# Spectral layer of a conv and attention kernel: half a DFT matrix, first weights on a second queue, second weights in halves

## The chip, the cores and the metric

The kernel runs on all eight cores of one Trainium2 chip. Each core takes one image of 16 x 16 positions with 96 channels through the whole network, with no exchange between cores. The metric is the device time of one execution in microseconds, that of the slowest core.

## What is computed

Four blocks follow each other; the change lies in the first part of the first. Cut to that:

```python
# x: (8, 16, 16, 96), one image per core
xn = layernorm(x, norm1_w, norm1_b)
xf = rfft2(xn, axes=(1, 2), norm='ortho')              # 16 x 9 = 144 positions
xf = xf.reshape(B, 16, 9, 8, 12)                       # 8 channel blocks of 12
o1 = einsum('bhwni,hwnio->bhwno', xf, w1c) + b1c       # complex weights per position
o1 = complex(relu(o1.real), relu(o1.imag))
xs = irfft2(o1.reshape(B, 16, 9, 96), s=(16, 16), norm='ortho')
x  = xs + x + mlp(layernorm(xs))
# then a 3x3 depthwise conv block with two-way decays and an MLP,
# attention with a binarized feed-forward, attention with a mixture of experts
```

## The kernel before

The program is written by hand: each engine has its own list of instructions, and semaphores order them. Nothing is looped over tiles; the 256 positions of the image are two halves of 128 partitions, and the order within an engine is the order of the text.

**Loading.** SP issues all large loads on one queue in a fixed order: the image X, the DFT matrix with some small constants (`pack["dft"]`), the first spectral weights `w0` in two halves, the second `w1` whole, the third `w2` in two halves, then the packs of the later stages (L321 to L332). ScalarE issues one small load, the taps of the later convolution (L825).

**DFT.** VectorE and GpSimd normalize the two halves of X into `normed` (`norm`, L965; the reciprocal root is GpSimd's, L1371). TensorE first runs `START_WAIT` warm products of no use to the result (`keep_warm`, L346), waits for the matrix and both halves of `normed`, and then makes the real and the imaginary part of the spectrum, each as a sum over two halves, with 144 columns per product (L413 to L417):

```python
for ri in (0, 1):
    for h in range(HALVES):
        ins = mm(psum[0:C, DFT_BANK + ri, 0:POS], normed[:, h, :], dft[:, h, POS * ri:POS * ri + POS],
                 start=(h == 0), stop=(h == HALVES - 1))
    ins.then_inc(dft_filled, 1)
```

Half h of the positions is image rows 8h to 8h + 7. Shifting an image by 8 rows multiplies its spectrum at vertical frequency k by (-1)^k, so the second half of the matrix is the first with the odd rows of the spectrum negated.

**Weights.** The 12 outputs of a channel block are made in three loads of four (`LOADS`, `CHUNK_O`), each split into two and two (`SPLIT`). VectorE multiplies the real spectrum with the weights (`by_real`, L1048) and the second two outputs with the imaginary one (`by_imag`, L1054); GpSimd multiplies the first two with the imaginary one (L1406), from a copy that ScalarE makes (`spectrum_im`, L840). TensorE sums over the 12 channels of each block (`re_sums`, L435, for the real products; `im_sums`, L442, for the imaginary), ScalarE copies the sums out (`copy_sums`, L845), TensorE turns them (`turn_sums`, L450), ScalarE and VectorE apply the ReLU (L850, L1075), and TensorE makes the inverse DFT (L494).

**Taps.** Between these TensorE combines the convolution's taps (`combined_taps`, L425) from a split of the taps in three bfloat16 parts. ScalarE makes the high part (L831), VectorE the remainder (L1030), ScalarE the middle part (L838), VectorE the low part (L1035). In ScalarE's list the middle part stands behind the wait for the DFT matrix and the bias of the spectrum's constant term (`dc`, L835). In VectorE's list the low part stands ahead of the real spectrum's scaling (L1041). `DFT_WAIT` further warm products stand between taps and first sums.

Of the kernel before, what the change touches and what calls it, by code (L numbers as in the profile page):

```python
# [18 lines left out]
ACT = mybir.ActivationFunctionType  # L19
# [3 lines left out]
HH, WW, C = 16, 16, 96  # L23
P = 128
TOK = HH * WW
HALVES = TOK // P
# [4 lines left out]
WF = WW // 2 + 1  # L31
POS = HH * WF
# [5 lines left out]
CHUNK_O = 4  # L38
LOADS = BS // CHUNK_O
SPLIT = CHUNK_O // 2  # L40

INNER = 2 * C
PIECES = 4
# [13 lines left out]
UP_FIRST, UP_REST = (0, 1), (2,)  # L57

WARM = 64
START_WAIT, DFT_WAIT = 10, 4  # L60


QG = 5
# [24 lines left out]
QKV_W = 2 * NH * STRIP + C  # L88

PACKS = {  # L90
    "dft": {"dft": HALVES * 2 * POS, "n1_g": 1, "n1_b": 1, "combine": 3 * PIECES},
    "w0": {"spec_w": 2 * CHUNK_O * POS, "block": STRIP, "minus_block": STRIP},
    "w1": {"spec_w": 2 * CHUNK_O * POS},
    "w2": {"spec_w": 2 * CHUNK_O * POS},
# [25 lines left out]
def build_program(nc):  # L120
    dram_in = lambda name, shape: nc.dram_tensor(name, shape, F32, kind="ExternalInput").ap()
    x_d = dram_in("x", (P, HALVES * C))
    pack_d = {n: dram_in(f"pack_{n}", (PACK_ROWS[n], spots(w)[1])) for n, w in PACKS.items()}
# [3 lines left out]
    with ctx:  # L127
# [3 lines left out]
        def sem(name):  # L131
            return ctx.enter_context(nc.semaphore(name))

        psum = ctx.enter_context(nc.psum_tensor("psum", [P, 8, 512], F32))
# [3 lines left out]
        pack = {n: sb(f"pack_{n}_sb", [PACK_ROWS[n], spots(w)[1]]) for n, w in PACKS.items()}  # L138

        def part(n, name, rows=P):  # L140
            lo, hi = spots(PACKS[n])[0][name]
            return pack[n][0:rows, lo:hi]

        dft = part("dft", "dft").rearrange("p (h n) -> p h n", h=HALVES)
        spec_w = [part(f"w{i}", "spec_w", WROWS).rearrange("p (o s) -> p o s", s=POS) for i in range(LOADS)]
        block, minus_block = part("w0", "block", WROWS), part("w0", "minus_block", C)
        taps = part("taps", "taps", TAP_ROWS)
# [62 lines left out]
        idle = sb("idle", [P, 2])  # L210


        x_loaded, w0_first, w0_last, w2_first, w2_last = (sem(n) for n in ("x_loaded", "w0_first", "w0_last", "w2_first", "w2_last"))
        pack_loaded = {n: sem(f"pack_{n}_loaded") for n in PACKS}
        stored = sem("stored")

# [101 lines left out]

        block_ctx = ctx.enter_context(nc.Block())

        @block_ctx.sync  # L321
        def _(sp):
            sp.dma_start(X[:, :, :].rearrange("p h c -> p (h c)"), x_d).then_inc(x_loaded, 16)
            sp.dma_start(pack["dft"][:, :], pack_d["dft"]).then_inc(pack_loaded["dft"], 16)
            halfway = 2 * SPLIT * POS
            sp.dma_start(pack["w0"][:, 0:halfway], pack_d["w0"][:, 0:halfway]).then_inc(w0_first, 16)
            sp.dma_start(pack["w0"][:, halfway:], pack_d["w0"][:, halfway:]).then_inc(w0_last, 16)
            sp.dma_start(pack["w1"][:, :], pack_d["w1"]).then_inc(pack_loaded["w1"], 16)
            sp.dma_start(pack["w2"][:, 0:halfway], pack_d["w2"][:, 0:halfway]).then_inc(w2_first, 16)
            sp.dma_start(pack["w2"][:, halfway:], pack_d["w2"][:, halfway:]).then_inc(w2_last, 16)  # L330
            for name in ("in", "l0", "m0", "l1", "l2", "l3"):
                sp.dma_start(pack[name][:, :], pack_d[name]).then_inc(pack_loaded[name], 16)  # L332

            for t in range(HALVES):
                sp.wait_ge(e_added, HALVES * (NE - 1) + t + 1)
                sp.dma_start(out_d[:, C * t:C * t + C], X[:, t, :]).then_inc(stored, 16)
            sp.wait_ge(stored, 16 * HALVES)

        @block_ctx.tensor
        def _(pe):  # L340
# [70 lines left out]
            pe.wait_ge(pack_loaded["dft"], 16)  # L411
            pe.wait_ge(normed_ready, HALVES)
            for ri in (0, 1):  # L413
                for h in range(HALVES):
                    ins = mm(psum[0:C, DFT_BANK + ri, 0:POS], normed[:, h, :], dft[:, h, POS * ri:POS * ri + POS],
                             start=(h == 0), stop=(h == HALVES - 1))
                ins.then_inc(dft_filled, 1)  # L417

            strip = lambda j: slice(STRIP * j, STRIP * j + STRIP)

# [9 lines left out]
            def re_sums(i, first, last, piece):  # L430

                pe.wait_ge(by_re_ready, piece)
                for j in range(first, last):
                    o = 2 * (CHUNK_O * i + j)
                    mm(psum[strip(j), SPEC_BANK + i, 0:2 * POS], block,  # L435
                       by_re[:, o:o + 2, :].rearrange("p r s -> p (r s)"), start=True, stop=False)

            def im_sums(i, first, last):

                for r in range(2):  # L440
                    for j in range(first, last):
                        ins = mm(psum[strip(j), SPEC_BANK + i, POS * r:POS * r + POS], block[0:C] if r else minus_block,  # L442
                                 by_im[:, 2 * (CHUNK_O * i + j) + 1 - r, :], start=False, stop=bool(r))
                return ins
# [24 lines left out]
            pe.wait_ge(ident_ready, 1)  # L469
            turn_sums(0)  # L470
            combined_taps(5)
            re_sums(1, 0, CHUNK_O, 3)
            pe.wait_ge(by_im_pool, 2)
            im_sums(1, 0, SPLIT)
            pe.wait_ge(by_im_dve, 2)
            im_sums(1, SPLIT, CHUNK_O).then_inc(spec_filled, 1)
            re_sums(2, 0, SPLIT, 4)
            re_sums(2, SPLIT, CHUNK_O, 5)
            pe.wait_ge(by_im_pool, 3)
            im_sums(2, 0, SPLIT)  # L480
            pe.wait_ge(by_im_pool, 4)
            im_sums(2, SPLIT, SPLIT + 1)
            pe.wait_ge(by_im_dve, 3)
# [310 lines left out]
        def _(act):  # L794
# [28 lines left out]
                                         bias=mlp[m][1][:, k:k + 1]).then_inc(hidden_ready, 1)  # L823

            act.dma_start(pack["taps"][:, :], pack_d["taps"]).then_inc(pack_loaded["taps"], 16)  # L825
            act.wait_ge(idle_ready, 1)
            load_table(ACT.Gelu)
            part_rows = lambda n: slice(STRIP * n, STRIP * n + TAP_ROWS)
            act.wait_ge(pack_loaded["taps"], 16)
            act.wait_ge(taps_zero, 1)  # L830
            nc.scalar.activation(tap_parts[part_rows(0), :], taps, ACT.Copy).then_inc(tap_high, 1)  # L831
            act.wait_ge(pack_loaded["dft"], 16)
            act.wait_ge(dc_zero, 1)

            nc.scalar.activation(dc[:, 0:1], part("dft", "n1_b", C), ACT.Copy, scale=float(TOK) ** 0.5).then_inc(dc_ready, 1)  # L835

            act.wait_ge(tap_rest_ready, 1)
            nc.scalar.activation(tap_parts[part_rows(1), :], tap_rest[:, :], ACT.Copy).then_inc(tap_middle, 1)  # L838
            act.wait_ge(dft_filled, 2)
            nc.scalar.activation(spectrum_im[:, :], psum[0:C, DFT_BANK + 1, 0:POS], ACT.Copy,  # L840
                                 scale=part("dft", "n1_g", C)).then_inc(spectrum_act, 1)
# [122 lines left out]
        def _(dve):  # L964
# [80 lines left out]
            def by_real(i, first, last):  # L1045

                weights, rows, (_, n, width) = weight_rows(i, first, last)
                nc.vector.tensor_tensor(by_re[:, rows, :], weights, psum[0:WROWS, DFT_BANK, 0:POS].unsqueeze(1).broadcast_to(  # L1048
                    [WROWS, n, width]), ALU.mult).then_inc(by_re_ready, 1)
# [12 lines left out]
            by_real(0, SPLIT, CHUNK_O)  # L1062
            dve.wait_ge(spectrum_act, 1)
            by_imag(0, SPLIT)
            dve.wait_ge(pack_loaded["w1"], 16)
            by_real(1, 0, CHUNK_O)
            by_imag(1, SPLIT)
            dve.wait_ge(w2_first, 16)
            by_real(2, 0, SPLIT)
# [296 lines left out]
        def _(pool):  # L1366
# [32 lines left out]
            pool.wait_ge(pack_loaded["dft"], 16)  # L1399
            nc.gpsimd.tensor_copy(combine[:, :], part("dft", "combine", PART_ROWS)).then_inc(combine_ready, 1)  # L1400
            pool.wait_ge(spectrum_act, 1)
            for i, first, last, loaded in ((0, 0, SPLIT, w0_first), (1, 0, SPLIT, pack_loaded["w1"]),
                                           (2, 0, SPLIT, w2_first), (2, SPLIT, SPLIT + 1, w2_last)):
                pool.wait_ge(loaded, 16)
                weights, rows, shape = weight_rows(i, first, last)
                nc.gpsimd.tensor_tensor(by_im[:, rows, :], weights[0:C],  # L1406
                                        spectrum_im[:, :].unsqueeze(1).broadcast_to(shape), ALU.mult
                                        ).then_inc(by_im_pool, 1)
# [49 lines left out]
def constants():  # L1458

    y, x = np.divmod(np.arange(TOK), WW)  # L1460
    kh, kw = np.divmod(np.arange(POS), WF)
    angle = 2 * np.pi * (np.outer(y, kh) / HH + np.outer(x, kw) / WW)
    norm = TOK ** -0.5
    dft = np.concatenate([np.cos(angle), -np.sin(angle)], 1) * norm
    twice = np.where((kw == 0) | (kw == WW // 2), 1.0, 2.0)
    idft = np.stack([np.cos(angle) * twice * norm, -np.sin(angle) * twice * norm], 0).transpose(0, 2, 1)
    near = lambda d: 0.25 * 0.4 * 0.6 ** np.abs(d) * np.where(d == 0, 2.0, 1.0)
    dy, dx = y[:, None] - y[None, :], x[:, None] - x[None, :]
    mixer = np.eye(TOK) + near(dx) * (dy == 0) + near(dy) * (dx == 0)
    block = np.pad(np.repeat(np.eye(NB), BS, axis=0), ((0, 0), (0, STRIP - NB)))  # L1470
    block = np.concatenate([block, np.eye(NB, STRIP)], 0)
    combine = np.pad(np.kron([[1, 1, 1, 0], [0, 1, -1, 0], [0, 1, 1, 1]], np.eye(3)), ((0, STRIP - TAP_ROWS), (0, 0)))
    i, j = np.divmod(np.arange(NE * NE), NE)
    f = lambda v: np.ascontiguousarray(v, dtype=np.float32)
    return {
        "dft": {"dft": f(dft.reshape(HALVES, P, 2 * POS).transpose(1, 0, 2).reshape(P, -1)),
                "combine": f(np.tile(combine, (3, 1)))},
        "w0": {"block": f(block), "minus_block": f(-block)},
        "l0": {"idft": f(idft.reshape(PG, KP, TOK).transpose(1, 0, 2).reshape(KP, -1))},
        "l1": {"centre": f(np.eye(C) - 1 / C), "mix": f(mixer.reshape(P, HALVES, TOK).reshape(P, -1))},  # L1480
        "l3": {"rank": f(np.tile(np.concatenate([j < i, j > i])[None, :], (P, 1)))},
    }
# [71 lines left out]
```

## Time and profile before

| what | us |
|---|---|
| median of 3 runs (range) | 97.56 (97.17 to 100.71) |
| the profiled execution | 96.95 |
| span of its slowest core (first to last instruction) | 95.2 |
| spans of all eight cores | 94.5 to 95.2 |
| TensorE busy, share of the span | 82.9, 87% |
| VectorE / ScalarE / GpSimd busy | 61.0 / 43.9 / 25.5 |

The profile is that of the slowest core; the rows further down that are of another core say so. Times in the rows count from the span's start. A busy TensorE is not one at its peak, as products are pipelined and their ends modelled. Idle time of an engine costs nothing where another one sets the end.

### The profile page before, as it was taken

The page shows a single profiled execution, that of the slowest core. Times are in us where ns is not written, and L with a number is a line of the kernel's source. Part 1 is how long each engine was busy: PE and PEld are TensorE (multiplying, and loading weights), DVE is VectorE, ACT ScalarE, POOL GpSimd, SP SyncE. Part 2 cuts the span into 40 slices and gives each one's busy share as a digit, 9 for nine tenths or more (in the row PEclk, how much of TensorE's full clock was granted, in tenths as well). Part 3 has the DMA queues.
Part 4 walks back from the last instruction along what each step waited for, and adds up shares of the span by engine and source line. Part 5 has one row for each costly group of instructions (what it writes and reads, how often), then busy time and mean ns, then how long its engine had stood idle before and what let it go on. Part 6 is the DMA issues. An engine that isn't in the chain of part 4 may idle for free.

```text
span 95.2 us, 1739 instructions; the slowest of 8 cores (94.5 to 95.2 us)
## 1 busy us (share of the span) xinstructions
PE 82.9 (87%) x604; PEld 58.7 (62%) x604; DVE 61.0 (64%) x210; ACT 43.9 (46%) x135; POOL 25.5 (27%) x56
## 2 busy tenths in 40 slices
PE   5939989999999998999789889799697896899990
PEld 2335546769379883876466458363564644899990
DVE  3349594685784568544898376838469946495751
ACT  4327431115521032582599560346429958396410
POOL 7145499450730044040002040000600113043000
PEclk9999999999999999999999999999999999999999
DMA  1979999996000000000000000000000000000001
GB/s 37 127 233 263 261 354 390 390 298 261 19 3 0 0 0 0 7 0 0 0 3 0 7 0 0 0 0 0 3 3 7 0 0 0 0 0 0 0 7 41
DMA packets 2052, 6.46 MB, mean 68 GB/s; under 512 B 490, under 2 KB 755, under 8 KB 1915
## 3 DMA queue, kind: packets, MB, share of 16 engines
q1 hardware_dynamic: 2025, 6.34, 22.1%
q8 instruction: 5, 0.08, 0.4%
q14 instruction: 4, 0.03, 0.1%
q10 hardware_dynamic: 18, 0.01, 0.0%
HBM read 6.25 MB, written 0.10 MB: 67 GB/s over the span
## 4 chain that ended last, share of the span: by engine, by line
PE 54%; ACT 16%; DVE 12%; DMA 9%; issue 3%; SPq 2%; POOL 2%; DVEq 0%; POOLq 0%; ACTq 0%
ACT probs L917 10%; DMA pack_w_sb<-pack_w 9%; PE psum L784 6%; PE psum L517 4%; PE psum L775 4%; PE psum L396 3%; PE psum L404 3%; ACT L812 3%; PE psum L636 2%; PE psum L346 2%; PE psum L603 2%; PE psum L435 2%; DVE normed L983 2%; PE psum L532 2%; PE psum L494 2%
## 5 line engine op out<-in xcount | busy, mean ns | idle before, releaser
L1371 POOL TENSOR_TENSOR rstd<-moments,exponent 128x1 f32<-128x1 f32 x18 | 9.9, 559 | 35.0 <-DVE moments L1177 14.4
L346 PE MATMUL psum<-warm 128*64 128x512 bf16 x37 | 11.7, 430 | 1.0 <-POOL warm L1382 1.0
L917 ACT ACTIVATE probs<-psum,nmax 128x128 f32<-128x128 f32 (+1 forms) x24 | 9.8, 429 | 4.2 <-DVE nmax L1206 4.2
L346 PEld LDWEIGHTS psum<-warm 128*64 128x64 bf16 x37 | 3.8, 121 | 6.5 <-issue 3.7
L1206 DVE TENSOR_REDUCE nmax<-psum 128x1 f32<-128x128 f32 (+1 forms) x24 | 6.7, 350 | 1.6 <-PE psum L603 1.6
L812 ACT ACT_TABLE_LOAD x5 | 6.4, 1283 | 1.5 <-PEq L1549 1.4
L627 PE MATMUL psum<-ident,probs 128*128 128x128 f32 x36 | 5.9, 288 | 0.8 <-ACT probs L917 0.5
L784 PEld LDWEIGHTS psum<-pack_l_sb,hidden 128*128 128x128 f32 x48 | 5.8, 192 | 0.2
L1406 POOL TENSOR_TENSOR by_im<-pack_w_sb,spectrum_im 96x576 f32<-96x576 f32 (+1 forms) x4 | 5.0, 1256 | 3.2 <-DMA pack_w_sb<-pack_w 1.6
L784 PE MATMUL psum<-pack_l_sb,hidden 128*128 128x96 f32 x48 | 5.8, 273 | 0.0
L1440 POOL COPY rec_wide<-rec 128x64 f32<-128x64 f32 (+1 forms) x6 | 1.4, 254 | 16.3 <-DVE rec L1219 16.3
L603 PE MATMUL psum<-qk_t 32*128 32x128 f32 (+1 forms) x48 | 4.2, 365 | 1.6 <-DVE qk_t L1199 1.3
L627 PEld LDWEIGHTS psum<-ident,probs 128*128 128x128 f32 x36 | 3.8, 140 | 2.8 <-ACT probs L917 1.9
L1213 DVE COPY probs_t<-psum 128x384 f32<-128x384 f32 x10 | 5.1, 542 | 0.6 <-PE psum L627 0.6
L917 ACT ACTIVATION_READ_ACCUMULATOR probs<-psum,nmax 128x1 f32 x24 | 5.1, 214 | 0.0
L1048 DVE TENSOR_TENSOR by_re<-pack_w_sb,psum 104x576 f32<-104x576 f32 (+1 forms) x5 | 4.2, 869 | 1.2 <-DMA pack_w_sb<-pack_w 1.1
L960 ACT ACTIVATE hidden<-psum,pack_l_sb 128x256 f32<-128x256 f32 x9 | 3.9, 471 | 2.2 <-PE psum L775 2.2
L775 PE MATMUL psum<-normed_t,pack_l_sb 96*128 96x256 f32 x18 | 4.5, 387 | 0.0
L517 PE MATMUL psum<-tap_w,pieces 97*128 97x192 f32 x24 | 4.2, 330 | 0.0
L603 PEld LDWEIGHTS psum<-qk_t 32*128 32x128 f32 x48 | 2.3, 183 | 3.0 <-DVE qk_t L1199 2.1
L517 PEld LDWEIGHTS psum<-tap_w,pieces 97*128 97x128 f32 x24 | 3.9, 190 | 0.4 <-issue 0.4
L935 ACT ACTIVATE qh<-qy,qscale 128x128 f32<-128x128 f32 (+1 forms) x4 | 1.7, 457 | 4.1 <-DVE qscale L1248 4.1
(221 smaller groups left out, 183.5 us busy)
## 6 DMA issues: line engine op xcount, KB each, us to landing
pack_l_sb<-pack_l SPq DMA_DIRECT2D x1, 1898.0 KB, 17.5
pack_l_sb<-pack_l SPq DMA_DIRECT2D x1, 837.5 KB, 10.9
pack_w_sb<-pack_w SPq DMA_DIRECT2D x3, 234.0 KB
pack_l_sb<-pack_l SPq DMA_DIRECT2D x1, 674.5 KB, 12.9
pack_w_sb<-pack_w SPq DMA_DIRECT2D x1, 468.0 KB
pack_l_sb<-pack_l SPq DMA_DIRECT2D x1, 385.0 KB, 9.2
pack_m_sb<-pack_m SPq DMA_DIRECT2D x1, 337.5 KB, 9.2
pack_dft_sb<-pack_dft SPq DMA_DIRECT2D x1, 295.0 KB, 4.9
```

The source lines that it names most:

```text
L346: mm(psum[0:WARM, bank, :], warm[:, :], warm[:, :].unsqueeze(1).broadcast_to([P, 512 // WARM, WARM]), start=True, stop=True)
L517: ins = mm(psum[:, PIECE_BANKS[k], 0:INNER], pieces[:, k, dy:dy + HH, :].rearrange("p y x -> p (y x)"), tap_w[:, k, dy, :], start=(dy == 0 ...
L603: ins = mm(psum[:, SCORE_BANKS[h], cols], qk_t[rows, u, 0, half(part_of)], qk_t[rows, u, 1, moving], start=False, stop=(part_of > 0))
L627: ins = nc.tensor.transpose(psum[:, PROBS_TURN[h], half(n)], probs[:, h, half(n)], ident)
L775: mm(psum[:, eup_bank(n), 0:TOK], e_w1[:, e, half(k)], normed_t[:, :], start=True, stop=True).then_inc(eup_filled, 1)
L784: ins = mm(psum[:, edown_bank(e, t), 0:C], hidden[:, e, k, half(t)], e_w2[:, e, k, :], start=(k == 0), stop=(k == HT - 1))
L812: nc.scalar.activation(idle[:, 1:2], idle[:, 0:1], f)
L917: ins = nc.scalar.activation(probs[:, h, cols], psum[:, SCORE_BANKS[h], cols], ACT.Exp, bias=nmax[:, t, h:h + 1], accum_out=prob_sums[:, t ...
L1206: ins = nc.vector.tensor_reduce(nmax[:, t, h:h + 1], psum[:, SCORE_BANKS[h], cols], AX.X, ALU.max, negate=True)
L1213: nc.vector.tensor_copy(probs_t[:, h, :], psum[:, PROBS_TURN[h], 0:BLOCKS]).then_inc(probs_dve, 1)
L1371: nc.gpsimd.tensor_tensor(rstd[:, l, t:t + 1], moments[:, l, t, 1:2], exponent[:, t:t + 1], ALU.pow).then_inc(rstd_ready, 1)
L1406: nc.gpsimd.tensor_tensor(by_im[:, rows, :], weights[0:C], spectrum_im[:, :].unsqueeze(1).broadcast_to(shape), ALU.mult).then_inc(by_im_po ...
```

## The change

The DFT matrix is loaded for the first half of the positions only. The products of the second half use it directly for even rows of the spectrum, and a negated copy `dft_minus` for odd rows, made by ScalarE (128 x 144 values) when the matrix has landed. The first half of `w0` is issued by ScalarE behind the taps; SP's queue no longer has it. `w1` is loaded in two halves with a semaphore each. ScalarE makes the middle part of the taps ahead of its wait for the matrix. TensorE's sums of the third load are reordered, and there is one warm product less at the start.

```diff
-START_WAIT, DFT_WAIT = 10, 4
+START_WAIT, DFT_WAIT = 9, 4
-    "dft": {"dft": HALVES * 2 * POS, "n1_g": 1, "n1_b": 1, "combine": 3 * PIECES},
+    "dft": {"dft": 2 * POS, "n1_g": 1, "n1_b": 1, "combine": 3 * PIECES},
-        dft = part("dft", "dft").rearrange("p (h n) -> p h n", h=HALVES)
+        dft = part("dft", "dft").rearrange("p (r k w) -> p r k w", r=2, w=WF)
+        dft_minus = sb("dft_minus", [P, 2, HH // 2, WF])
...
+        halfway = 2 * SPLIT * POS
         def _(sp):
             sp.dma_start(X[:, :, :].rearrange("p h c -> p (h c)"), x_d).then_inc(x_loaded, 16)
             sp.dma_start(pack["dft"][:, :], pack_d["dft"]).then_inc(pack_loaded["dft"], 16)
-            halfway = 2 * SPLIT * POS
-            sp.dma_start(pack["w0"][:, 0:halfway], pack_d["w0"][:, 0:halfway]).then_inc(w0_first, 16)
             sp.dma_start(pack["w0"][:, halfway:], pack_d["w0"][:, halfway:]).then_inc(w0_last, 16)
-            sp.dma_start(pack["w1"][:, :], pack_d["w1"]).then_inc(pack_loaded["w1"], 16)
+            sp.dma_start(pack["w1"][:, 0:halfway], pack_d["w1"][:, 0:halfway]).then_inc(w1_first, 16)
+            sp.dma_start(pack["w1"][:, halfway:], pack_d["w1"][:, halfway:]).then_inc(w1_last, 16)
...
             for ri in (0, 1):
-                for h in range(HALVES):
-                    ins = mm(psum[0:C, DFT_BANK + ri, 0:POS], normed[:, h, :], dft[:, h, POS * ri:POS * ri + POS],
-                             start=(h == 0), stop=(h == HALVES - 1))
-                ins.then_inc(dft_filled, 1)
+                spectrum = psum[0:C, DFT_BANK + ri, 0:POS].rearrange("p (k w) -> p k w", w=WF)
+                mm(spectrum, normed[:, 0, :], dft[:, ri, :, :], start=True, stop=False)
+                mm(spectrum[:, 0:HH:2, :], normed[:, 1, :], dft[:, ri, 0:HH:2, :], start=False, stop=False)
+                pe.wait_ge(dft_minus_ready, 1)
+                mm(spectrum[:, 1:HH:2, :], normed[:, 1, :], dft_minus[:, ri, :, :], start=False, stop=True
+                   ).then_inc(dft_filled, 1)
...
-            re_sums(1, 0, CHUNK_O, 3)
+            re_sums(1, 0, CHUNK_O, 4)
...
-            re_sums(2, 0, SPLIT, 4)
-            re_sums(2, SPLIT, CHUNK_O, 5)
+            re_sums(2, 0, SPLIT, 5)
             pe.wait_ge(by_im_pool, 3)
             im_sums(2, 0, SPLIT)
+            re_sums(2, SPLIT, CHUNK_O, 6)
             pe.wait_ge(by_im_pool, 4)
...
             act.dma_start(pack["taps"][:, :], pack_d["taps"]).then_inc(pack_loaded["taps"], 16)
+            act.dma_start(pack["w0"][:, 0:halfway], pack_d["w0"][:, 0:halfway]).then_inc(w0_first, 16)
...
             nc.scalar.activation(tap_parts[part_rows(0), :], taps, ACT.Copy).then_inc(tap_high, 1)
-            act.wait_ge(pack_loaded["dft"], 16)
-            act.wait_ge(dc_zero, 1)
-
-            nc.scalar.activation(dc[:, 0:1], part("dft", "n1_b", C), ACT.Copy, scale=float(TOK) ** 0.5).then_inc(dc_ready, 1)
-
             act.wait_ge(tap_rest_ready, 1)
             nc.scalar.activation(tap_parts[part_rows(1), :], tap_rest[:, :], ACT.Copy).then_inc(tap_middle, 1)
+            act.wait_ge(pack_loaded["dft"], 16)
+            nc.scalar.activation(dft_minus[:, :, :, :], dft[:, :, 1:HH:2, :], ACT.Copy, scale=-1.0).then_inc(dft_minus_ready, 1)
+            act.wait_ge(dc_zero, 1)
+
+            nc.scalar.activation(dc[:, 0:1], part("dft", "n1_b", C), ACT.Copy, scale=float(TOK) ** 0.5).then_inc(dc_ready, 1)
...
-            dve.wait_ge(pack_loaded["w1"], 16)
-            by_real(1, 0, CHUNK_O)
+            dve.wait_ge(w1_first, 16)
+            by_real(1, 0, SPLIT)
+            dve.wait_ge(w1_last, 16)
+            by_real(1, SPLIT, CHUNK_O)
...
-            for i, first, last, loaded in ((0, 0, SPLIT, w0_first), (1, 0, SPLIT, pack_loaded["w1"]),
+            for i, first, last, loaded in ((0, 0, SPLIT, w0_first), (1, 0, SPLIT, w1_first),
```

## Rows read from the trace of the kernel before

**Rows 1.** Spans and granted clock of the cores: the slowest core.

```profile
core 1: 95.2 us, clock 1.000
```

**Rows 2.** Chain of waits of core 1 (start us, length us, what): links before 18 us.

```profile
2.69 8.17 DMA pack_w_sb<-pack_w
10.89 1.37 DVE by_re L1048
...
12.30 0.69 PE psum L435 x8
...
17.11 1.56 PE psum L494 x12
```

**Rows 3.** List of waits to 18 us: waiter, releaser: total us, times, longest.

```profile
DVE by_re L1048 <- DMA pack_w_sb<-pack_w: 1.1, 1, 1.1
...
PE psum L435 <- DVE by_re L1048: 0.5, 1, 0.5
```

**Rows 4.** Timeline of TensorE, core 1 (start us, length us, instructions).

```profile
6.24 1.19 PE L415 MATMUL psum<-pack_dft_sb,normed 128*96 128x144 f32 x8 [1.58 <-DMA pack_dft_sb<-pack_dft]
7.34 0.83 PE L425 MATMUL psum<-tap_parts,combine 73*97 73x192 bf16 x8
...
9.20 0.69 PE L435 MATMUL psum<-by_re,pack_w_sb 104*32 104x288 f32 x8
...
14.35 0.44 PE L435 MATMUL psum<-by_re,pack_w_sb 104*32 104x288 f32 x2
...
15.47 0.53 PE L450 MATMUL psum<-ident,sums 128*96 128x128 f32 x3
```

**Rows 5.** Chain of waits of core 5: TensorE's sums of loads 0 and 1.

```profile
9.12 0.69 PE psum L435 x8
...
11.71 0.65 PE psum L435 x8
12.36 0.71 PE psum L442 x16
```

**Rows 6.** Timeline of VectorE, core 1.

```profile
5.76 0.33 DVE L983 TENSOR_SCALAR normed<-X,moments,rstd 128x96 f32<-128x96 f32 x1 [0.19 <-POOL rstd L1371]
...
8.97 0.80 DVE L1054 SCALAR_TENSOR_TENSOR by_im<-pack_w_sb,pack_dft_sb,psum 96x576 f32<-96x576 f32 x1
...
13.55 0.74 DVE L1048 TENSOR_TENSOR by_re<-pack_w_sb,psum 104x576 f32<-104x576 f32 x1
```

**Rows 7.** Timeline of ScalarE, its queue (ACTq) and GpSimd, core 1.

```profile
0.79 0.57 ACTq L825 DMA_DIRECT2D pack_taps_sb<-pack_taps  x1
...
6.38 0.36 ACT L838 ACTIVATE tap_parts<-tap_rest 9x192 bf16<-9x192 f32 x1
...
7.92 1.40 POOL L1406 TENSOR_TENSOR by_im<-pack_w_sb,spectrum_im 96x576 f32<-96x576 f32 x1 [1.55 <-ACT spectrum_im L840]
```

**Rows 8.** DMA issues: transfer, issuer, count, KB each, us from issue to landing.

```profile
pack_w_sb<-pack_w SPq DMA_DIRECT2D x3, 234.0 KB
...
pack_dft_sb<-pack_dft SPq DMA_DIRECT2D x1, 295.0 KB, 4.9
```

**Rows 9.** Stretches of core 1: length, engines' busy us, PEclk, DMA share, GB/s.

```profile
4.66:6.24 1.58, 0.00 (x1) 0.03 (x1) 0.77 (x3) 0.09 (x1) 1.12 (x3) 1.00 0.68 202
6.24:10.87 4.63, 4.59 (x47) 3.09 (x47) 2.86 (x5) 2.68 (x9) 1.53 (x2) 1.00 1.01 265
```

**Rows 10.** Timeline of core 2: second normed half and DFT.

```profile
4.71 0.33 DVE L983 TENSOR_SCALAR normed<-X,moments,rstd 128x96 f32<-128x96 f32 x1 [0.20 <-POOL rstd L1371]
...
5.91 1.59 PE L415 MATMUL psum<-pack_dft_sb,normed 128*96 128x144 f32 x8 [0.44 <-DMA pack_dft_sb<-pack_dft]
```

**Rows 11.** Weight loads of the first warm products: core 1, then core 2.

```profile
3.56 0.62 PEld L346 LDWEIGHTS psum<-warm 128*64 128x64 bf16 x3 [0.25 <-issue]
...
3.98 0.18 PEld L346 LDWEIGHTS psum<-warm 128*64 128x64 bf16 x1 [0.25 <-issue]
4.41 0.18 PEld L346 LDWEIGHTS psum<-warm 128*64 128x64 bf16 x1 [0.25 <-issue]
```

More of the change, by code:

```diff
@@ L210, in build_program @@
         idle = sb("idle", [P, 2])
-        x_loaded, w0_first, w0_last, w2_first, w2_last = (sem(n) for n in ("x_loaded", "w0_first", "w0_last", "w2_first", "w2_last"))
+        x_loaded, w0_first, w0_last, w1_first, w1_last, w2_first, w2_last = (
+            sem(n) for n in ("x_loaded", "w0_first", "w0_last", "w1_first", "w1_last", "w2_first", "w2_last"))
+        dft_minus_ready = sem("dft_minus_ready")
         pack_loaded = {n: sem(f"pack_{n}_loaded") for n in PACKS}
@@ L831, in _ @@
             nc.scalar.activation(tap_parts[part_rows(0), :], taps, ACT.Copy).then_inc(tap_high, 1)
+            act.wait_ge(tap_rest_ready, 1)
+            nc.scalar.activation(tap_parts[part_rows(1), :], tap_rest[:, :], ACT.Copy).then_inc(tap_middle, 1)
             act.wait_ge(pack_loaded["dft"], 16)
+            nc.scalar.activation(dft_minus[:, :, :, :], dft[:, :, 1:HH:2, :], ACT.Copy, scale=-1.0).then_inc(dft_minus_ready, 1)
             act.wait_ge(dc_zero, 1)
             nc.scalar.activation(dc[:, 0:1], part("dft", "n1_b", C), ACT.Copy, scale=float(TOK) ** 0.5).then_inc(dc_ready, 1)
-            act.wait_ge(tap_rest_ready, 1)
-            nc.scalar.activation(tap_parts[part_rows(1), :], tap_rest[:, :], ACT.Copy).then_inc(tap_middle, 1)
             act.wait_ge(dft_filled, 2)
@@ L1475, in constants @@
     return {
-        "dft": {"dft": f(dft.reshape(HALVES, P, 2 * POS).transpose(1, 0, 2).reshape(P, -1)),
+        "dft": {"dft": f(dft[0:P]),
                 "combine": f(np.tile(combine, (3, 1)))},
```

## The prediction

> **What bounds the kernel now.** The spans of the eight cores come first: the slowest takes 95.2 us [rows 1], and the profiled execution took 96.95 us, so 1.75 us lie outside the span. The cores exchange nothing, so whichever is last sets the time. Next is the chain of waits on that core. Its first long link is a transfer of spectral weights; the first product that needs them starts at 10.89, and the inverse DFT starts at 17.11 [rows 2]. The change touches nothing after that, so the remaining 78.1 us stay as they are and I sum only the time up to 17.11.
>
> The list of waits and TensorE's timeline say who is idle before it. TensorE waits 1.6 us for the DFT matrix [rows 4]. VectorE waits 1.1 us for the second weights, and TensorE in turn 0.5 us for VectorE [rows 3]. TensorE's timeline then cuts the stretch into parts: DFT from 6.24 to 7.34 (1.10), taps and warm products to 9.20 (1.86), the first sums to 12.30 (3.10), sums one and two to 15.47 (3.17), turning and ReLU to 17.11 (1.64), together 10.87 us [rows 2, 4]. Core 5 shows how much of this is waiting: there the first sums start at 9.12 and the second at 11.71, 2.59 us, with TensorE's links back to back [rows 5]. So 0.51 of the 3.10 is the wait.
>
> The 3.17 can be checked too. One load's products take 0.69 us (real, core 1) and 0.71 us (imaginary, core 5) [rows 2, 5]; two loads are 2.80. The other 0.37 is a wait on VectorE: its last real product runs from 13.55 to 14.29, and TensorE takes it up at 14.35 [rows 4, 6].
>
> **The DFT matrix, halved.** The pack shrinks from 590 to 302 columns, from 295 KB to 151 KB [rows 8]. TensorE pays for it: per part (real, imaginary) one 144-column and two 72-column products replace two of 144. Each product is two passes in the trace (eight passes for four products), so eight become twelve. Are 72-column passes cheaper? Eight passes of 144 columns fill 1.10 us, 0.14 each; twelve of 96 columns take 1.56, 0.13 each [rows 2, 4]. The columns hardly count, so I price four extra passes at 0.13: **+0.52 us**. The lower bound, if half the columns cost half the time, is 0.
>
> The odd rows also wait for ScalarE's negated copy. It starts when the matrix lands; the nearest row is a ScalarE copy of 192 columns, 0.36 us [rows 7], so some 0.42 with start and signal. TensorE gets there after four passes, 0.52. The wait costs 0; if ScalarE were still busy with the taps then, it would cost up to another 0.36. Behind it on TensorE stand the imaginary part, the taps and all sums, so each 0.1 of it would reach the end. The dc bias, now behind the copy, is ready about 0.65 after landing; VectorE needs it only once the real spectrum is filled, about 1.0.
>
> **When the DFT can start (unknown).** It needs the matrix and both normed halves. On core 1 the second half is finished at 6.09, on core 2 at 5.04 [rows 6, 10], so without the matrix the start would be between 5.1 and 6.1. The matrix is 144 KB smaller: at the 202 GB/s of 4.66 to 6.24 [rows 9] that is 0.73 us. But ScalarE's queue now carries 234 KB of weights at the same time. If the two queues share evenly, 151 KB of weights pass before the matrix is complete, 302 instead of 295 KB; if all 234 pass, 385. That is 0.03 to 0.45 us later. SP issues the matrix at about 1.2; ScalarE issues the weights only behind the taps, whose issue takes 0.57 [rows 7], so at about 1.4: the matrix has a small lead. From 0.73 earlier to 0.45 later I take **-0.15 us**; the bound downward is -1.1, where normed alone decides.
>
> The trace has no row with two large transfers in flight on two queues; its one transfer of ScalarE is the small taps load. The Trainium skill (DMA: Bandwidth & Descriptors, Issuing engines are not separate DMA queues) says that DMAs of different issuing engines run on the same 16 engines and interleave, so that a second queue saves only issue time. No run here shows it so far; by it the term would be +0.03 to +0.45 instead of -0.15.
>
> **Weights earlier.** Ahead of the second weights 144 KB fewer are moved: at 265 GB/s [rows 9], 0.56 us, so the whole lands at 10.3 instead of 10.87, and its first half of 234 KB another 0.90 us before, at 9.4. VectorE then has no long wait: by_imag of the first load ends at 9.77 before and near 9.8 now, the two real halves run at 9.8 and 10.5, and its last real product, with the same work between as before, ends near 13.2 instead of 14.29 [rows 6]. TensorE, by the sum, wants the second sums at 6.24 - 0.15 + 1.62 + 1.86 + 2.59 = 12.2, when they have been there since 11.2. The wait goes: **-0.51 us**.
>
> GpSimd's first product starts 0.5 later with the imaginary spectrum (7.92 before [rows 7]), at 8.3, and of its four products of 1.40 (the last is half as large) the third ends at 12.5. TensorE needs that at about 13.9. It is hidden, with 1.4 us of cover.
>
> **Order of the last sums.** The first half's imaginary products of load 2 move ahead of the second half's real ones. TensorE now wants that last real product near 14.3; with VectorE done at 13.2 the wait of 0.37 goes: **-0.37 us**. If the weights were not earlier, the reorder alone would still fill most of it.
>
> **Taps, queue and warm product.** The new issue on ScalarE, at 0.57, delays its table load and the first tap part to about 3.7. VectorE's remainder of the taps needs that; it stands before the first normalizing operation, which waits for GpSimd's rstd and starts at about 4.2 on an early core (its second at 4.71 [rows 10]). It fits with about 0.1 to spare: 0, at worst +0.2 on such a core. The last tap part leaves the path behind the matrix; it hid behind the DFT anyway: 0. SP issues as many transfers as before (one less, one split), so the later packs keep their time; the last half of the first weights moves up. The warm product taken out at the start lies in front of TensorE's 1.6 us of waiting: 0.
>
> **Sum.** +0.52 - 0.15 - 0.51 - 0.37 = -0.51 us on 96.95: 96.44 in the profile's terms. The runs shown begin at 97.17 and have their median at 97.56, so the profile lies 0.2 to 0.6 below a run. With 0.22 on top I forecast **96.7 us**.
>
> **Rivals.** *The second queue takes back what the half matrix saved* (0.24): the matrix lands 0.45 later, the other terms stay: +0.52 + 0.45 - 0.88 = +0.09, 97.3 us. For it speaks that 234 KB are asked for before the matrix is in; against it the matrix's lead. *The start is free* (0.20): the matrix is no longer last, the DFT starts where normed allows, 5.2; -1.04 and -0.36 make 95.8, and with cheap 72-column passes 95.3. Core 2's 5.04 [rows 10] speaks for it, core 1's 6.09 [rows 6] against.
>
> *A core stays at the lower clock* (0.06), the rival on the other side. Core 1's last three warm weight loads fit into 0.62 us, while core 2's still come every 0.43 us at 4.41 and its DFT takes 1.59 against 1.19 us [rows 4, 10, 11]; 512 columns in 0.43 us are 1.2 GHz. The clock rises somewhere in this stretch, by core. With one warm product less, a core whose rise comes late may get it only after the first sums: the 2.96 us from 6.24 to 9.20 then last nearly twice as long and the whole is near 99.5. It decides where products are still at 1.2 GHz after 8 us. Against it: the DFT follows within two microseconds. My forecast keeps 0.50.
>
> **Chances and range.** 2% of 97.56 is about what a measurement of this kernel can tell from no change: 95.6 and 99.5. Nearly everything lies between. Faster takes the lower part of the free start, 0.06; slower most of the clock case, 0.05; within, 0.89. The range is from 95.7 (free start) to 97.9 (late matrix, and the spread of 0.6 of the runs).
>
> **What would show it.** TensorE's DFT has twelve passes and takes about 1.6 us; more means that it waited for the copy. Its start against 6.24 decides between forecast, first and second rival. VectorE's wait for spectral weights should be under 0.3, and TensorE's for by_re gone. DFT start to inverse DFT should be 10.5 instead of 10.87. I am wrong if VectorE waits for the first weights on ScalarE's queue, if the copy is late, or if a later stage gives the gain back.

## The result, and the profile after

The changed kernel takes **99.3 us** (median of 4 runs, 98.99 to 99.86). The kernel before, on the same chip, took 98.19 (4 runs, 97.17 to 100.71); in the three later comparisons its medians were 97.26, 97.18 and 97.14. The ratio is 1.0203, with a 95% interval from 1.0149 to 1.0258: a loss, though whether it exceeds 2% is unclear. Ratios leave out runs in which a whole die was slow and runs more than 1.5% above the fastest of the same kernel, while medians and ranges take all. The forecast was 96.7 with a range to 97.9. The profiled execution took 99.14 us, with 97.4 in the span: again about 1.7 outside it.

The first view is the spans of the cores of the changed kernel (core, span, mean granted clock).

```profile
core 0: 93.4 us, clock 1.000
core 1: 96.1 us, clock 0.997
core 2: 96.1 us, clock 0.982
core 3: 94.0 us, clock 1.000
core 4: 97.4 us, clock 1.000
core 5: 93.4 us, clock 1.000
core 6: 94.3 us, clock 1.000
core 7: 97.1 us, clock 1.000
```

The eight have split. Before, all cores took 94.5 to 95.2, the slowest in [rows 1]. Now four are quicker than any of these (93.4 to 94.3), four slower (96.1 to 97.4), and the slowest sets the time. So two questions: what did the quick ones gain, and what happened to the others?

The chain of waits of the slowest core, 4, answers to [rows 2] (start us, length us, what).

```profile
1.23 5.28 DMA pack_dft_sb<-pack_dft
6.56 0.79 PE psum L419 x2
...
9.07 1.28 PE psum L431 x8
10.35 1.85 PE psum L350 x4
12.20 1.12 PE psum L441 x8
...
19.37 1.56 PE psum L500 x12
```

Before, the chain went through the transfer of the second weights and VectorE to the inverse DFT at 17.11. Now it goes through the DFT matrix and then through TensorE alone, to 19.37. No weights stand in it. From there to the end every core takes 78.0 to 78.2 us, in both kernels, so the whole difference arises before the inverse DFT.

TensorE's timeline answers to [rows 4]; here the quick core 0 (start us, length us, instructions; in brackets the idle time ahead and what ended it).

```profile
0.99 4.05 PE L350 MATMUL psum<-warm 128*64 128x512 bf16 x9 [0.99 <-POOL warm L1392]
5.45 0.46 PE L419 MATMUL psum<-pack_dft_sb,normed 128*96 128x144 f32 x2 [0.41 <-DVE normed L991]
5.75 0.32 PE L420 MATMUL psum<-pack_dft_sb,normed 128*96 128x72 f32 x2
5.90 0.33 PE L422 MATMUL psum<-dft_minus,normed 128*96 128x72 f32 x2
...
6.65 0.82 PE L431 MATMUL psum<-tap_parts,combine 73*97 73x192 bf16 x8
7.41 1.05 PE L350 MATMUL psum<-warm 128*64 128x512 bf16 x4
8.59 0.69 PE L441 MATMUL psum<-by_re,pack_w_sb 104*32 104x288 f32 x8
...
11.11 0.69 PE L441 MATMUL psum<-by_re,pack_w_sb 104*32 104x288 f32 x8
...
15.39 1.55 PE L500 MATMUL psum<-filtered,pack_l_sb 96*128 96x96 f32 x12
```

The same view of core 4:

```profile
0.99 4.05 PE L350 MATMUL psum<-warm 128*64 128x512 bf16 x9 [0.99 <-POOL warm L1392]
6.56 0.79 PE L419 MATMUL psum<-pack_dft_sb,normed 128*96 128x144 f32 x2 [1.51 <-DMA pack_dft_sb<-pack_dft]
...
8.86 1.49 PE L431 MATMUL psum<-tap_parts,combine 73*97 73x192 bf16 x8
10.28 1.92 PE L350 MATMUL psum<-warm 128*64 128x512 bf16 x4
12.13 1.19 PE L441 MATMUL psum<-by_re,pack_w_sb 104*32 104x288 f32 x8
...
15.10 0.69 PE L441 MATMUL psum<-by_re,pack_w_sb 104*32 104x288 f32 x8
...
19.37 1.55 PE L500 MATMUL psum<-filtered,pack_l_sb 96*128 96x96 f32 x12
```

The same instructions last almost twice as long: four warm products of 512 columns take 1.92 us on core 4 and 1.05 on core 0, the first real sums 1.19 and 0.69. That is 1.2 GHz against 2.4, up to about 13 us; the next real sums, at 15.10, take 0.69 on both. Part by part, core 0 then core 4: DFT 1.20 and 2.30, taps and warm products 1.94 and 3.27, first sums 2.52 and 2.97, the rest to the inverse DFT 4.28 and 4.27. Together 9.94 and 12.81. The difference, **2.87 us**, is what the lower clock costs core 4; 1.11 more come from its later start (6.56 against 5.45). The sum, 3.98, is the distance between the spans (97.4 and 93.4).

Which cores are slow? Those whose matrix came late. On cores 1, 2, 4 and 7 TensorE stood still for 1.4 to 1.8 us between the nine warm products (end 5.04) and the DFT (start 6.42 to 6.86); on the other four for 0.4 to 1.1 (start 5.45 to 5.97). On cores 1, 4 and 7 every product through the DFT lasts as at 1.2 GHz, and no earlier rise is recorded; core 2 is different. Its clock records themselves show a fall. The windows view of core 2 after has the length, each engine's busy time (TensorE, its weight loads, VectorE, ScalarE, GpSimd), granted clock, DMA share and GB/s of a stretch.

```profile
5.00:8.30 3.30, 1.49 (x16) 1.45 (x16) 1.15 (x4) 0.44 (x3) 0.19 (x1) 1.00 0.90 251
8.40:11.70 3.30, 3.30 (x19) 1.46 (x18) 3.30 (x6) 1.77 (x5) 2.77 (x2) 0.50 1.01 258
11.80:18.00 6.20, 6.03 (x83) 3.60 (x77) 2.91 (x6) 2.60 (x7) 4.92 (x4) 1.00 1.06 367
```

Here the DFT still ran at 2.4 GHz (6.86 to 8.08), but the granted clock then fell to half and stayed there until about 11.8, while TensorE was busy throughout; the fall came after the 1.8 us of idle time ahead of the DFT. (On core 4 the view reads 1.00 in the same stretch, as it does before the first record of a change; there the durations tell the clock.)

VectorE on core 0 answers to [rows 3] and [rows 6], which are of core 1 before:

```profile
6.95 1.49 DVE L1056 TENSOR_TENSOR by_re<-pack_w_sb,psum 104x576 f32<-104x576 f32 x2 [0.21 <-DMA pack_w_sb<-pack_w]
...
11.14 1.44 DVE L1056 TENSOR_TENSOR by_re<-pack_w_sb,psum 104x576 f32<-104x576 f32 x2
```

The wait of 1.1 us for the second weights is gone; what is left is 0.21 ahead of the first load. Its last real product ends at 12.58 instead of 14.29.

### The profile page after: what moved, and what is told of

It is laid out like the page before. It is cut to its first block, busy times and chain, and to the rows that moved or that the text cites. A ratio compares the mean times of both kernels' runs of the same rounds, so it can differ in the third digit from the quotient of the medians.

```text
span 97.4 us, 1747 instructions; the slowest of 8 cores (93.4 to 97.4 us)
## 1 busy us (share of the span) xinstructions
PE 85.7 (88%) x607; PEld 60.6 (62%) x607; DVE 60.1 (62%) x211; ACT 44.1 (45%) x136; POOL 25.5 (26%) x56
## 4 chain that ended last, share of the span: by engine, by line
PE 61%; ACT 16%; DVE 10%; DMA 5%; issue 3%; POOL 2%; SPq 0%; DVEq 0%; POOLq 0%; ACTq 0%
ACT probs L925 10%; PE psum L790 5%; DMA pack_dft_sb<-pack_dft 5%; PE psum L350 4%; PE psum L523 4%; PE psum L781 4%; PE psum L400 3%; PE psum L408 3%; ACT L818 3%; PE psum L441 2%; PE psum L642 2%; PE psum L609 2%; PE psum L448 2%; DVE normed L991 2%; PE psum L431 2%
## 5 line engine op out<-in xcount | busy, mean ns | idle before, releaser
L350 PE MATMUL psum<-warm 128*64 128x512 bf16 x36 | 13.0, 479 | 1.0 <-POOL warm L1392 1.0
L1056 DVE TENSOR_TENSOR by_re<-pack_w_sb,psum 104x576 f32<-104x576 f32 x6 | 4.2, 746 | 0.0
```

The source lines that it names most:

```text
L350: mm(psum[0:WARM, bank, :], warm[:, :], warm[:, :].unsqueeze(1).broadcast_to([P, 512 // WARM, WARM]), start=True, stop=True)
```

## The experiments

My theory, called the idle time below: the second queue delays the matrix, and with nine warm products TensorE then stands still, by which some cores run the DFT and what follows at 1.2 GHz. Its rivals: the missing warm product alone does it, or the smaller matrix, the copy or the halves cost the time. Below, "late" counts the core spans above 95.9 us among all executions; the changed kernel has 11 in 32. The kernel before has 6 in 488, counted in its 61 executions in which every core's mean granted clock is above 0.9 (in all 65, 19 in 520).

**Ten warm products again (e1).** The changed kernel with

```diff
-START_WAIT, DFT_WAIT = 9, 4
+START_WAIT, DFT_WAIT = 10, 4
```

> The changed kernel with ten warm products at the start again instead of nine. Theory 1 (the clock): the change loses its time on cores whose TensorE clock is still at 1.2 GHz when the DFT runs. If the missing warm product alone did that, the cores behave as before the change and the gain of the other parts appears: 96.0 to 97.0 us. Theory 2 (the late matrix): the weights on ScalarE's queue make the matrix late, TensorE stands idle from 5 to 6.5 us, and one warm product more can't bridge that: 98.3 to 99.3 us, with some cores still above 96 us of span.

Measured: 98.54 (96.23 to 99.37, 6 runs, no interval), 9 late spans in 48. The share is smaller than with nine (these are few executions), but five of the six runs are above 97.9: the missing product alone does not explain the loss.

**Fourteen (e2).** The changed kernel with

```diff
-START_WAIT, DFT_WAIT = 9, 4
+START_WAIT, DFT_WAIT = 14, 4
```

> The changed kernel with fourteen warm products at the start. At 1.2 GHz they last until about 7.0 us, at 2.4 GHz from 4 us on until about 5.5. Under both readings of the clock theory every core has its clock when the DFT or the taps run, and no core's span is above 95.5: 96.0 to 96.8 us. Against it, if the late matrix itself and not the clock costs the time: 99 us as in the changed kernel.

Measured: 96.61 (96.14 to 96.97), ratio to before 0.9933 [0.9910, 0.9956], no late span in 96 (highest 95.3). The whole loss is gone, and the half matrix, the copy and the halves are all still there: none of them costs the time by itself. In its profile the warm products reach up to the DFT on four cores; on the other four TensorE still stands idle for 0.3 to 0.7 us, and every core runs the DFT at 2.4 GHz.

**The kernel before with nine (e3).**

```diff
-START_WAIT, DFT_WAIT = 10, 4
+START_WAIT, DFT_WAIT = 9, 4
```

> The kernel before with nine warm products instead of ten, nothing else. Theory 1 in its narrow form (the missing product alone): cores that stay at 1.2 GHz appear here too, 98.5 to 100 us. If the second queue is needed for it as well: 97.2 to 98.0 us, as the kernel before.

Measured: 97.06 (96.91 to 98.23), ratio 1.0012 [0.9977, 1.0048], 4 late spans in 96: no difference in time. Its profile shows why, in TensorE's timeline of core 0:

```profile
6.05 2.23 PE L415 MATMUL psum<-pack_dft_sb,normed 128*96 128x144 f32 x8 [1.01 <-DMA pack_dft_sb<-pack_dft]
8.08 1.48 PE L425 MATMUL psum<-tap_parts,combine 73*97 73x192 bf16 x8
9.50 1.20 PE L346 MATMUL psum<-warm 128*64 128x512 bf16 x4
10.63 0.69 PE L435 MATMUL psum<-by_re,pack_w_sb 104*32 104x288 f32 x8
...
16.87 1.33 PE L494 MATMUL psum<-filtered,pack_l_sb 96*128 96x96 f32 x10
```

and of core 6, whose clock was in time:

```profile
6.00 1.22 PE L415 MATMUL psum<-pack_dft_sb,normed 128*96 128x144 f32 x8 [0.96 <-DMA pack_dft_sb<-pack_dft]
...
9.03 0.69 PE L435 MATMUL psum<-by_re,pack_w_sb 104*32 104x288 f32 x8
...
16.43 1.55 PE L494 MATMUL psum<-filtered,pack_l_sb 96*128 96x96 f32 x12
```

Core 0 ran the DFT at 1.2 GHz (2.23 us for 1.22), and taps and part of the warm products with it. Its first sums came 1.60 later than core 6's (10.63 against 9.03), yet its inverse DFT only 0.44. With nine products the kernel before meets the slow clock too, on three cores of this profile (0, 2 and 3); the waits behind the first sums, VectorE's for the second weights among them, had room for part of it. Core 2, whose inverse DFT came at 18.36, shows that this room is limited.

**The first half of the weights back on SP's queue (e4).** The changed kernel, with nine warm products, and

```diff
+            sp.dma_start(pack["w0"][:, 0:halfway], pack_d["w0"][:, 0:halfway]).then_inc(w0_first, 16)
             sp.dma_start(pack["w0"][:, halfway:], pack_d["w0"][:, halfway:]).then_inc(w0_last, 16)
...
-            act.dma_start(pack["w0"][:, 0:halfway], pack_d["w0"][:, 0:halfway]).then_inc(w0_first, 16)
```

> The changed kernel with the first half of the first weights back on SP's queue behind the DFT matrix, nine warm products. Theory 2: the matrix of half the size is alone on its way and lands some 0.7 us sooner than before the change, the DFT starts between 5.1 and 5.6 us on all cores soon after the warm products, the clock follows, and the time is 95.5 to 96.3 us. Theory 1 in its narrow form: nine warm products are too few here too, 98 us or more.

Measured: 97.05 (96.14 to 98.79), ratio 0.9943 [0.9906, 0.9979], 3 late spans in 96, each in a run of 98.0 or more. Neither time that I expected came. ScalarE's negated copy tells by when the matrix is in. Its line on core 4, first of the changed kernel, then of e4:

```profile
6.54 0.33 ACT L842 ACTIVATE dft_minus<-pack_dft_sb 128x144 f32<-128x144 f32 x1 [1.80 <-DMA pack_dft_sb<-pack_dft]
```

```profile
4.24 0.33 ACT L842 ACTIVATE dft_minus<-pack_dft_sb 128x144 f32<-128x144 f32 x1
```

Over the eight cores it starts at 4.41 to 6.84 in the changed kernel and at 4.13 to 5.10 in e4. Between the two profiles the queue alone delays the copy by up to 2.66 us (core 2: 6.84 for 4.18) and takes back what the half matrix had saved: the DFT starts at 6.13 in the mean (before 6.03), in e4 at 5.38. The Trainium skill (DMA: Bandwidth & Descriptors, Issuing engines are not separate DMA queues) says that transfers of different issuing engines share the same 16 engines and interleave; this pair of runs agrees, 4.13 to 5.10 against 4.41 to 6.84.

One core of e4's profile is still late. TensorE's timeline of core 5:

```profile
5.81 0.77 PE L420 MATMUL psum<-pack_dft_sb,normed 128*96 128x144 f32 x2 [0.77 <-DVE normed L991]
...
8.09 1.49 PE L432 MATMUL psum<-tap_parts,combine 73*97 73x192 bf16 x8
...
18.92 1.33 PE L501 MATMUL psum<-filtered,pack_l_sb 96*128 96x96 f32 x10
```

There normed, not the matrix, came last, so a late matrix is not needed. Five other cores of this profile (1, 2, 3, 4 and 6) also began the DFT at 1.2 GHz (1.40 to 1.97 us for 1.20), but TensorE had stood still for less than 0.4 us; they had 2.4 GHz from the taps on, and none is late.

**That kernel with eleven and with fourteen (e5, e6).** e4 with

```diff
-START_WAIT, DFT_WAIT = 9, 4
+START_WAIT, DFT_WAIT = 11, 4
```

> The changed kernel with the first half of the first weights back on SP's queue and eleven warm products instead of nine. There the matrix lands at 4.1 to 5.1 us and the DFT starts behind the normalizing, at 5.2 to 5.8. If the clock is the whole remaining loss, eleven products (until 5.9 us at 1.2 GHz) close the gap before the DFT, hardly a core misses its clock and the time is 95.6 to 96.4 us, below both kernels. If the late cores come from the other parts of the change, it stays at 97 us with single runs above 98.

Measured: **96.36** (96.13 to 96.5, 6 runs), ratio 0.9923 [0.9901, 0.9944], no late span in 48 (highest 94.7). It is quicker than both kernels, than the one before by 0.8%.

```diff
-START_WAIT, DFT_WAIT = 9, 4
+START_WAIT, DFT_WAIT = 14, 4
```

> The same queue order with fourteen warm products. The warm products then end between 5.8 and 7.2 us and hold the DFT back, whenever the matrix lands. If the second queue harms only through the late matrix and the gap in front of the DFT, this equals the kernel with the weights on ScalarE's queue and fourteen products: 96.4 to 96.8 us. If the second queue also costs or gains later (weights landing later or earlier), the two differ by 0.3 us or more.

Measured: 96.58 (96.5 to 96.77), ratio 0.9947 [0.9928, 0.9965], no late span in 64. It equals e2 (96.61), which differs only in the queue: with fourteen products the queue neither helps nor harms.

**The kernel before with fourteen (e7).**

```diff
-START_WAIT, DFT_WAIT = 10, 4
+START_WAIT, DFT_WAIT = 14, 4
```

> The kernel before with fourteen warm products, nothing else. Theory: before the change TensorE waits for the second weights until 10.9 us anyway, so a later but safe clock gains nothing: 97.0 to 97.5 us, with no runs above 98. Rival: the 0.65 us that the changed kernel gains with fourteen products are the warm products' own, and this kernel gains the same: 96.4 to 96.8 us.

Measured: 97.07 (96.75 to 97.63), ratio 1.0003 [0.9984, 1.0022], no late span in 96. Warm products alone gain nothing in the median: the waits of before hide the rest.

**Only the halves and the order of the sums (e8).** The kernel before, whole matrix, ten warm products, with the edit below (VectorE's and GpSimd's waits for the second weights, not shown, are split to match)

```diff
-            sp.dma_start(pack["w1"][:, :], pack_d["w1"]).then_inc(pack_loaded["w1"], 16)
+            sp.dma_start(pack["w1"][:, 0:halfway], pack_d["w1"][:, 0:halfway]).then_inc(w1_first, 16)
+            sp.dma_start(pack["w1"][:, halfway:], pack_d["w1"][:, halfway:]).then_inc(w1_last, 16)
...
-            re_sums(2, 0, SPLIT, 4)
-            re_sums(2, SPLIT, CHUNK_O, 5)
+            re_sums(2, 0, SPLIT, 5)
             pe.wait_ge(by_im_pool, 3)
             im_sums(2, 0, SPLIT)
+            re_sums(2, SPLIT, CHUNK_O, 6)
```

> The kernel before with only the second weights in two halves and the new order of the last sums; whole matrix, weights on SP's queue, old order of the taps, ten warm products. By the prediction's terms the wait of 0.37 us on the last real product goes and part of the 0.51 us on the second weights (their last half lands no earlier): 96.5 to 97.0 us. If the whole gain hangs on the smaller matrix: 97.2 us as before. Since TensorE then has less waiting in which a late clock can hide, single cores may stand further out than in the kernel before.

Measured: 97.17 (96.35 to 99.02), ratio 0.9989 [0.9958, 1.0020]. The median of all core spans falls from 94.9 to 94.3, but the runs spread upward, with 2 late spans in 96 (highest 97.2). The typical core gains 0.6 us; the slowest of eight gives it back. The time is that which I expected if the gain hung on the smaller matrix; e9 shows that it does not.

**The same with fourteen (e9).** e8 with

```diff
-START_WAIT, DFT_WAIT = 10, 4
+START_WAIT, DFT_WAIT = 14, 4
```

> The kernel before with the second weights in halves, the new order of the last sums and fourteen warm products. If the halves and the order bring their 0.5 us and only single late cores hid it with ten products, this is 96.4 to 96.8 us with no run above 97.2, as the whole change with fourteen. If the smaller matrix is needed for the gain: 97.0 to 97.2 us.

Measured: 96.62 (96.4 to 96.75), ratio 0.9944 [0.9930, 0.9957], no late span in 48. Two small edits with enough warm products bring what the whole change brings with fourteen (96.61). With the smaller matrix and eleven products e5 is 0.26 lower in the median, but the intervals of the two ratios overlap, so that a gain from the smaller matrix itself is not shown.

**An early matrix and six warm products (e10).** e4 with

```diff
-START_WAIT, DFT_WAIT = 9, 4
+START_WAIT, DFT_WAIT = 6, 4
```

> The changed kernel with the first weights back on SP's queue, so with an early matrix, and only six warm products, which end near 3.8 us, 1.5 us before the DFT. If TensorE's idle stretch in front of the DFT is the cause, whatever makes it, many cores now have no clock at the DFT and the time is 98.5 to 100 us, as in the changed kernel. If the second queue is the cause by itself, it stays at 97 us as with nine products on SP's queue.

Measured: 98.63 (98.14 to 100.84), ratio 1.0134 [1.0110, 1.0157], 18 late spans in 48. TensorE's timeline of its slowest core, 6:

```profile
5.73 0.77 PE L420 MATMUL psum<-pack_dft_sb,normed 128*96 128x144 f32 x2 [1.97 <-DVE normed L991]
...
8.01 1.49 PE L432 MATMUL psum<-tap_parts,combine 73*97 73x192 bf16 x8
9.43 1.92 PE L351 MATMUL psum<-warm 128*64 128x512 bf16 x4
...
15.54 1.19 PE L442 MATMUL psum<-by_re,pack_w_sb 104*32 104x288 f32 x8
...
21.09 1.10 PE L501 MATMUL psum<-filtered,pack_l_sb 96*128 96x96 f32 x8
```

No second queue and an early matrix, and still a loss like that of the changed kernel, made by fewer warm products and the longer idle time behind them; on this core the second sums too, at 15.54, run at 1.2 GHz. The same kernel with eleven (e5) has none of it. The theory of the idle time stands, but the profiles narrow it. In those of all thirteen kernels 16 of 104 cores ran their taps, or part of them, at 1.2 GHz. On each of these TensorE had stood still for 0.77 to 1.99 us ahead of the DFT. But 17 other cores with idle times in this range had the clock, as core 0 of the kernel before:

```profile
0.99 3.83 PE L346 MATMUL psum<-warm 128*64 128x512 bf16 x10 [0.99 <-POOL warm L1382]
6.38 1.22 PE L415 MATMUL psum<-pack_dft_sb,normed 128*96 128x144 f32 x8 [1.56 <-DMA pack_dft_sb<-pack_dft]
```

Its ten products took 3.83 us, where ten at 1.2 GHz take 4.47: the clock had risen within them. Of the 33 cores with that much idle time, 12 show such a rise, and 1 of them lost the clock again; of the 21 whose warm products all ran at 1.2 GHz, 15 ran the taps so. With ten products in the kernel before, the clock rose within them on seven of eight cores; with nine in the changed kernel, on two.

**Fewer warm products behind the DFT (e11).** e5 with

```diff
-START_WAIT, DFT_WAIT = 11, 4
+START_WAIT, DFT_WAIT = 11, 2
```

> The queue order on SP with eleven warm products at the start and two instead of four between the taps and the first sums (0.25 us each). TensorE's list is now what sets the end for most cores, so up to 0.5 us could go: 95.9 to 96.3 us. The first sums wait for VectorE's real products after 0.2 us of that already, which then is the bound: 96.2 to 96.4 us.

Measured: 96.24 (4 runs, 96.14 to 97.7), ratio 0.9904 [0.9889, 0.9918], no late span in 32, though the run of 97.7 has one just at the limit (95.9): the ratio is within the interval of e5. Two warm products less are worth little, since VectorE's real products then bound the first sums: TensorE waits 0.31 to 0.59 us for them on all eight cores. In e5's core 4 they already do, with four:

```profile
7.18 1.05 PE L351 MATMUL psum<-warm 128*64 128x512 bf16 x4
8.42 0.69 PE L442 MATMUL psum<-by_re,pack_w_sb 104*32 104x288 f32 x8 [0.19 <-DVE by_re L1056]
```

## Why the prediction was wrong, step by step

- **"The warm product taken out at the start lies in front of TensorE's 1.6 us of waiting: 0." This is the step that failed**, together with the next one. The product belongs to idle time, but on TensorE that idle time is not free: on four of eight cores the DFT or what follows ran at 1.2 GHz (2.87 us on core 4). e2, against the changed kernel, and e10, against e4, move the loss by the number of warm products alone. I summed one core's critical path, where the time is that of the slowest of eight.
- **When the DFT can start, -0.15.** Measured +0.10 in the mean (6.13 for 6.03), from -0.93 on core 0 to +0.95 on core 2, beyond the upper bound of +0.45. The matrix has no lead that holds; the queue takes it back, as the first rival said. The price of that rival (97.3) was too low, since the late start also lengthens TensorE's idle time.
- **The clock rival was right in its mechanism, but not in its trigger alone.** Its sign to look for, products still at 1.2 GHz after 8 us, is what core 4 shows at 8.86, and its price is near (2.96 for 2.87). But it laid the late clock to the missing warm product only, and with ten (e1) most of the loss stays; the late matrix belongs to it. That its time fits so well (99.5 against 99.3) is partly luck: core 4 started 0.47 later than the sum has it (6.56 for 6.09), while at full clock the way to the inverse DFT is 0.57 shorter (9.94 on core 0 for 10.51), and the two nearly cancel. Its chance of 0.06 was too low. The argument against it, "the DFT follows within two microseconds", was not one: the late cores had stood still for 1.4 to 1.8. And I had already seen cores differ in when their clock rose [rows 11]; in each of the four executions of the changed kernel at least two of the eight cores are late.
- **The cover.** The waits that I took out, 0.51 and 0.37, were also what kept part of a late clock from reaching the end before (e3, cores 0 and 6: of 1.60 at the first sums 0.44 is left at the inverse DFT). This is read from two cores and was not tested by an edit of its own; e8, which takes the waits out and spreads the runs upward, fits it. To take them away was a gain only on cores whose clock is in time.
- **DFT in twelve passes, +0.52.** Mis-sized: 1.20 to 1.23 on the five cores at 2.4 GHz, against 1.10 on core 1 and 1.16 or 1.17 on six others before, so about +0.1. Passes of half the columns are cheaper (on core 0 those of 72 columns follow each other every 0.08, those of 144 every 0.13 to 0.15); a value near the lower bound was right.
- **Weights earlier -0.51, order -0.37.** Right against core 1, a little small: on core 0 the first sums take 2.52 (forecast 2.59, core 1 before 3.10) and the rest 4.28 (forecast 4.44, before 4.81). But core 0 itself took 2.53 and 4.81 before: the first term belongs to the core that set the time, and the wait that it removes was between 0 and 0.51 by core. How the two share the gain was not tried; e8 does both.
- **The copy and ScalarE's queue.** The wait on the copy is 0, as said: on no core is idle time of TensorE put down to it. The tap parts fitted too, the first from 3.20 to 3.55.
- **DFT start to inverse DFT, 10.5.** On the cores in time 9.94, 9.88 and 9.70 (cores 0, 3, 5); the sum there was too high mainly by the DFT's 0.42. The gain that I forecast is real on these; four cores lose it to the clock, and core 6, where VectorE waits for weights, takes 10.71.

Left open: why, among the cores whose clock had not risen within the warm products, only some miss it at a given idle time. In e4 core 5 missed it after 0.77 us, in e3 core 6 had it after 0.96. The earlier place of the middle tap part was not tried by itself, nor the changed queue with eleven products.

## What to carry to other kernels

Idle time of TensorE at a kernel's start need not be free cover, above all where the clock has not risen ahead of it: fill it with throwaway products up to the first real one, and when an edit moves that first product, count them anew. Read every core, since the slowest of eight decides, and a wait that you remove may have been hiding something that only some cores have. Before giving an early load a second queue, ask whom it delays: here it was the transfer that was wanted first.

## What the runs showed of the hardware

- After a short idle stretch the granted clock can fall again in the midst of work: on core 2 to 0.50 from 8.4 to 11.8, with TensorE busy all the time and 1.8 us of idle time ahead of the DFT. And it can stay down long: on e10's core 6 products still lasted as at 1.2 GHz at 15.54 (1.19 us for 0.69).
- Among 33 profiled cores with 0.77 us or more of idle time ahead of the DFT, 15 of the 21 whose warm products had all run at 1.2 GHz ran the taps at 1.2 GHz too, in part at least, and 1 of the 12 whose last warm products had been faster.
- Beside 234 KB on a second queue, a transfer of 151 KB that was issued first landed up to 2.7 us later by the copy that waits for it, and very unevenly over the cores (4.41 to 6.84, without the second queue 4.13 to 5.10).
- Four fp32 passes more, eight of the twelve on half the columns, cost about 0.1 us (1.20 to 1.23 against 1.10 to 1.17), where passes of 144 columns take 0.14 each.
